# LayerNorm statistics of all row tiles in a pass of their own, ahead of the Q/K/V projections

### Which function is being tuned?

```python
def _layernorm(x, axis=-1, eps=1e-5):
    m = jnp.mean(x, axis=axis, keepdims=True)
    v = jnp.var(x, axis=axis, keepdims=True)
    return (x - m) / jnp.sqrt(v + eps)

# x: (8, 4096, 1024) f32; Wq, Wk, Wv: (1024, 128); Wo: (128, 1024)
# w_gate, w_up: (4096, 1024); w_down: (1024, 4096)
def _weight_quant(w):                      # ternary, one scale per matrix
    scale = 1.0 / jnp.clip(jnp.mean(jnp.abs(w)), 1e-05)
    return jnp.clip(jnp.round(w * scale), -1.0, 1.0) / scale
def _act_quant(x):                         # int8, one scale per row
    scale = 127.0 / jnp.clip(jnp.max(jnp.abs(x), axis=-1, keepdims=True), 1e-05)
    return jnp.clip(jnp.round(x * scale), -128.0, 127.0) / scale
def _bitlinear(x, w):
    return jnp.einsum('bsi,oi->bso', _act_quant(x), _weight_quant(w))

# causal attention of one head on layernorm(x), then the gated FFN, both with residual
x = x + softmax(causal(Q @ K.T * 128**-0.5)) @ V @ Wo     # Q, K, V from layernorm(x)
n = _layernorm(x)
x = x + _bitlinear(silu(_bitlinear(n, w_gate)) * _bitlinear(n, w_up), w_down)
```

### What does the change do?

The first stage becomes two passes over x. The first pass loads each tile (two buffers, x_st), puts its sum and sum of squares into column i of p0s1 and p0sq, and handles two pieces of FFN weights per tile. Then mean, variance, reciprocal deviation and bias of all 32 tiles are computed at once on 128x32 arrays. The second pass loads each tile of x again (three buffers), normalizes it into one of two buffers, and transposes and projects as before, with one piece of FFN weights per tile. The transposed tile still has one buffer.

```diff
+    p0s1 = sb("p0s1", [128, NT], F32)
+    p0sq = sb("p0sq", [128, NT], F32)
...
+    def emit_xload_p0(i):
+        par = i % 2
+        w = []
+        if i >= 2:
+            w += [('V', v_s1p0[i - 2]), ('S', s_sqa[i - 2])]
+        v = sc.op('g', (lambda i=i, par=par: (lambda e: e.dma_start(
+            out=x_st[par], in_=x_d[i * 128:(i + 1) * 128, :])))(), waits=w, inc='DGX%d' % par, n=16)
+        dg_x0[i] = ('DGX%d' % par, v)
+
+    def emit_xload_p1p(i):
+        par = i % 3
         if i >= 3:
-            w += [('S', s_lastx[i - 3]), ('V', v_s1[i - 3])]
+            w = [('S', s_lastx[i - 3])]
+        elif i < 2:
+            w = [('V', v_s1p0[NT - 2 + i]), ('S', s_sqa[NT - 2 + i])]
+        else:
+            w = []
...
-    def emit_p1_A(i):        # sum on VectorE, squares on ScalarE
...
-    def emit_p1_B1(i):       # mean, m2, variance: GpSimd, VectorE, GpSimd
...
-    def emit_p1_B2(i):       # sqrt, reciprocal, bias, then normalize: ScalarE, VectorE, GpSimd, ScalarE
...
+    ln1b = [nqh_sb[:, 0:1024], nqh_sb[:, 3072:4096]]
+
+    def emit_p1_geo(i, s_ln1, lb):
...
+        src_ln1 = ln1b[lb]
         for c in range(HC):
-            tt = sc.op('t', (lambda c=c, par=par: (lambda e: e.transpose(
-                psA[par][:, c * 128:(c + 1) * 128], ln1_sb[:, c * 128:(c + 1) * 128], ident)))(),
+            tt = sc.op('t', (lambda c=c, par=par, src_ln1=src_ln1: (lambda e: e.transpose(
+                psA[par][:, c * 128:(c + 1) * 128], src_ln1[:, c * 128:(c + 1) * 128], ident)))(),
                 waits=tw if c == 0 else (), inc='T')
+        t_tr[i] = tt
...
-    emit_xload_p1(0)
-    emit_xload_p1(1)
-    emit_xload_p1(2)
-    emit_p1_A(0)
-    emit_p1_A(1)
-    emit_p1_B1(0)
     w1_next = 0
+    emit_xload_p0(0)
+    emit_xload_p0(1)
     for i in range(NT):
-        s_ln1x = emit_p1_B2(i)
-        if i + 1 < NT:
-            emit_p1_B1(i + 1)
-        if i + 2 < NT:
-            emit_p1_A(i + 2)
-        emit_p1_geo(i, s_ln1x)
-        for _ in range(3):
+        par = i % 2
+        xs = x_st[par]
+        v_s1p0[i] = sc.op('v', (lambda xs=xs, i=i: (lambda e: e.reduce_sum(
+            p0s1[:, i:i + 1], xs, axis=AX)))(), waits=[dg_x0[i]], inc='V')
+        sw = [dg_x0[i]]
+        if i >= 1:
+            sw.append(('S', s_sqa[i - 1]))
+        s_sqa[i] = sc.op('s', (lambda xs=xs, i=i: (lambda e: e.activation(
+            ln_scr, xs, AF.Square, accum_out=p0sq[:, i:i + 1])))(), waits=sw, inc='S')
+        if i + 2 < NT:
+            emit_xload_p0(i + 2)
+        for _ in range(2):
             if w1_next < len(wpieces):
                 emit_w1_piece(w1_next)
                 w1_next += 1
+    sc.op('v', lambda e: e.drain())
+    vv = sc.op('v', lambda e: e.tensor_scalar(m_all, p0s1, INV_D, None, ALU.mult),
+               waits=[('S', s_sqa[NT - 1])], inc='V')
...
+    gg = sc.op('g', lambda e: e.tensor_mul(bm_all, m_all, rstd_all), waits=[('V', vv)], inc='G')
+    v_chain = sc.op('v', lambda e: e.tensor_scalar(bm_all, bm_all, -1.0, None, ALU.mult),
+                    waits=[('G', gg)], inc='V')
+    emit_xload_p1p(0)
+    emit_xload_p1p(1)
+    emit_xload_p1p(2)
+    for i in range(NT):
+        par3 = i % 3
+        lb = i % 2
+        xs = x3[par3]
+        sw = [dg_x1p[i], ('V', v_chain)]
+        if i >= 2:
+            sw.append(('T', t_tr[i - 2]))
+        s_ln1 = sc.op('s', (lambda xs=xs, i=i, lb=lb: (lambda e: e.activation(
+            ln1b[lb], xs, AF.Identity, scale=rstd_all[:, i:i + 1],
+            bias=bm_all[:, i:i + 1])))(), waits=sw, inc='S')
+        s_lastx[i] = s_ln1
+        if i + 3 < NT:
+            emit_xload_p1p(i + 3)
+        emit_p1_geo(i, s_ln1, lb)
+        if w1_next < len(wpieces):
+            emit_w1_piece(w1_next)
+            w1_next += 1
```

More of the change, by code:

```diff
@@ L161, in _build @@
     dg_attnw = ('DGA', sc.cnt['DGA'])
-    dg_x = [None] * NT
     s_lastx = [0] * NT
-    def emit_xload_p1(i):
+    dg_x0 = [None] * NT
+    dg_x1p = [None] * NT
+    v_s1p0 = [0] * NT
+    s_sqa = [0] * NT
+    t_tr = [0] * NT
+    def emit_xload_p0(i):
[7 more added lines that the diff above has]
+    def emit_xload_p1p(i):
         par = i % 3
-        w = []
         if i >= 3:
-            w += [('S', s_lastx[i - 3]), ('V', v_s1[i - 3])]
+            w = [('S', s_lastx[i - 3])]
[3 more added lines that the diff above has]
+            w = []
         v = sc.op('g', (lambda i=i, par=par: (lambda e: e.dma_start(
-            out=x3[par], in_=x_d[i * 128:(i + 1) * 128, :])))(), waits=w, inc='DGX%d' % par, n=16)
-        dg_x[i] = ('DGX%d' % par, v)
+            out=x3[par], in_=x_d[i * 128:(i + 1) * 128, :])))(), waits=w, inc='DPX%d' % par, n=16)
+        dg_x1p[i] = ('DPX%d' % par, v)
     wpieces = []
@@ L214, in _build @@
     v_evQ = [0, 0]; s_evK = [0, 0]; v_evV = [0, 0]
[L216 to L225, removed]
@@ L226, in _build @@
-    s_sd = [0] * NT
-    v_rstd = [0] * NT
-    g_bm = [0] * NT
-    def emit_p1_A(i):
[L231 to L245, removed]
@@ L247, in emit_p1_B1 @@
-    def emit_p1_B1(i):
[L248 to L263, removed]
@@ L265, in emit_p1_B2 @@
-    def emit_p1_B2(i):
[L266 to L290, removed]
@@ L292, in emit_p1_geo @@
-    def emit_p1_geo(i, s_ln1):
+    ln1b = [nqh_sb[:, 0:1024], nqh_sb[:, 3072:4096]]
+    def emit_p1_geo(i, s_ln1, lb):
         par = i % 2
@@ L342, in _build @@
                 w1_next += 1
+    sc.op('v', lambda e: e.drain())
+    vv = sc.op('v', lambda e: e.tensor_scalar(m_all, p0s1, INV_D, None, ALU.mult),
+               waits=[('S', s_sqa[NT - 1])], inc='V')
+    vv = sc.op('v', lambda e: e.tensor_scalar(p0sq, p0sq, INV_D, None, ALU.mult), inc='V')
+    gg = sc.op('g', lambda e: e.tensor_mul(var_all, m_all, m_all), waits=[('V', vv)], inc='G')
+    sc.op('v', lambda e: e.drain())
+    vv = sc.op('v', lambda e: e.tensor_sub(var_all, p0sq, var_all),
+               waits=[('G', gg)], inc='V')
+    ss = sc.op('s', lambda e: e.activation(var_all, var_all, AF.Sqrt, bias=eps_c),
+               waits=[('V', vv)], inc='S')
+    vv = sc.op('v', lambda e: e.reciprocal(rstd_all, var_all), waits=[('S', ss)], inc='V')
+    gg = sc.op('g', lambda e: e.tensor_mul(bm_all, m_all, rstd_all), waits=[('V', vv)], inc='G')
+    v_chain = sc.op('v', lambda e: e.tensor_scalar(bm_all, bm_all, -1.0, None, ALU.mult),
+                    waits=[('G', gg)], inc='V')
+    emit_xload_p1p(0)
[18 more added lines that the diff above has]
+            w1_next += 1
     while w1_next < len(wpieces):
```

### What does the profiler show before the change?

One profiled execution on the slowest core, in us unless ns is written; L12 is line 12 of the kernel. 1 busy time (PEld: TensorE's weight loads), 2 busy tenths in 40 slices (PEclk: granted clock), 3 DMA queues, 4 the chain that ended last, 5 costly groups with the idle time before them and its releaser, 6 DMA issues.

```text
span 2705.3 us, 25585 instructions; the slowest of 8 cores (2683.8 to 2705.3 us)
## 1 busy us (share of the span) xinstructions
PE 1707.8 (63%) x9618; PEld 882.0 (33%) x9618; DVE 943.4 (35%) x1433; ACT 812.3 (30%) x797; POOL 76.6 (3%) x200
## 2 busy tenths in 40 slices
PE   1333331322212577877877877778778766999999
PEld 1332221312200233433433333333334333444444
DVE  2334346422157434344344334334433430111111
ACT  2334346633322233333333333333333330000000
POOL 1111100000001000000000000000000000000000
PEclk9755555656655689989989989889889888999999
DMA  6666667533368201101101101101011025444443
GB/s 149 188 200 187 187 198 249 192 108 106 106 209 262 102 32 39 47 32 39 47 25 46 47 24 47 39 32 47 32 39 47 16 82 198 156 156 156 156 153 112
DMA packets 74602, 290.08 MB, mean 107 GB/s; under 512 B 10864, under 2 KB 12912, under 8 KB 62192
## 3 DMA queue, kind: packets, MB, share of 16 engines
q1 hardware_dynamic: 42416, 177.29, 21.9%
q10 hardware_dynamic: 19584, 76.55, 7.1%
q0 software_dynamic: 12480, 34.61, 4.2%
HBM read 212.93 MB, written 76.55 MB: 107 GB/s over the span
## 4 chain that ended last, share of the span: by engine, by line
PE 58%; DVE 12%; DMA 9%; issue 8%; ACT 8%; DVEq 2%; POOL 2%; ACTq 0%; POOLq 0%; SPq 0%
PE pb L793 18%; PE pb L800 17%; PE pb L939 16%; DMA wdqh<-wdq_st 5%; DVE h_sb L812 3%; ACT kres L810 3%; DMA x_st<-x 2%; DVE st_cols L817 1%; ACT nqh_sb L284 1%; ACT wdq_st L420 1%; PE pb L504 1%; PE pb L306 1%; PE pb L479 1%; DVEq L409 1%; DVE wsums L205 1%
## 5 line engine op out<-in xcount | busy, mean ns | idle before, releaser
L793 PE MATMUL pb<-wgq,qres 128*128 128x512 bf16 x2048 | 808.5, 395 | 287.2 <-DVE qres L776 252.7
L800 PE MATMUL pb<-wuq,qres 128*128 128x512 bf16 x2048 | 806.5, 394 | 0.0
L939 PE MATMUL pb<-wdq_sb,nqt_in 128*128 128x512 bf16 x2048 | 445.1, 381 | 21.2 <-DMA nqt_in<-nqh 21.2
L812 DVE SCALAR_TENSOR_TENSOR h_sb<-pb,st_cols,kres 128x1024 f32<-128x1024 f32 x128 | 164.3, 1284 | 736.6 <-ACT kres L810 736.6
L793 PEld LDWEIGHTS pb<-wgq,qres 128*128 128x128 bf16 x2048 | 207.1, 101 | 552.4 <-issue 333.8
L810 ACT ACTIVATE kres<-pb,st_cols 128x1024 f32<-128x1024 f32 x128 | 142.5, 1114 | 495.8 <-PE pb L800 328.3
L800 PEld LDWEIGHTS pb<-wuq,qres 128*128 128x128 bf16 x2048 | 205.8, 100 | 253.1 <-issue 34.0
L939 PEld LDWEIGHTS pb<-wdq_sb,nqt_in 128*128 128x128 bf16 x2048 | 200.9, 98 | 265.2 <-issue 25.3
L504 PE MATMUL pb<-qres,kres 128*128 128x128 bf16 x528 | 52.0, 258 | 241.2 <-ACT pt L522 226.8
L870 ACT ACTIVATE nqh_sb<-h_sb,konst 128x4096 bf16<-128x4096 f32 x32 | 118.7, 3708 | 215.5 <-DVE h_sb L868 215.5
L949 DVE SCALAR_TENSOR_TENSOR out_sb<-pb,c_all,x_in 128x512 f32<-128x512 f32 x32 | 24.0, 751 | 430.5 <-PE pb L939 430.5
(11 more groups left out here) (155 smaller groups left out, 1444.8 us busy)
## 6 DMA issues: line engine op xcount, KB each, us to landing
nqh<-nqt_sb ACTq DMA_DIRECT2D x32, 1024.0 KB, 3.9
nqt_in<-nqh SPq DMA_DIRECT2D x32, 1024.0 KB, 5.3
x_st<-x POOLq DMA_DIRECT2D x38, 512.0 KB, 6.5
x_st<-x1h SPq DMA_DIRECT2D x32, 512.0 KB, 3.2
x_in<-x1h SPq DMA_DIRECT2D x32, 512.0 KB, 6.9
y<-out_sb ACTq DMA_DIRECT2D x32, 512.0 KB, 7.0
wstage<-x POOLq DMA_DIRECT2D x26, 512.0 KB, 6.5
nqh_sb<-wdt SPq DMA_DIRECT2D x19, 512.0 KB, 6.2
```

The costliest lines, as they stand in the source:

```text
L793: tt = sc.op('t', (lambda c=c, o0=o0, gb=gb, half=half, par=par: (lambda e: e.matmul(gb[:, half * 512:(half + 1) * 512], xqTb[par][:, c * ...
L800: tt = sc.op('t', (lambda c=c, o0=o0, ub=ub, half=half, par=par: (lambda e: e.matmul(ub[:, half * 512:(half + 1) * 512], xqTb[par][:, c * ...
L812: v_stt_q[(i, qtr)] = sc.op('v', (lambda qtr=qtr, ub=ub, i=i: (lambda e: e.scalar_tensor_tensor(h_sb[:, qtr * 1024:(qtr + 1) * 1024], ub, ...
L939: tt = sc.op('t', (lambda c=c, half=half, par=par: (lambda e: e.matmul(dps[par][:, half * 512:(half + 1) * 512], nqt_in[par][:, c * 128:(c ...
```

### What were the times without the change?

| | before |
|---|---|
| time, median of 3 runs (us) | 2702.36 |
| lowest and highest run (us) | 2700.91, 2851.75 |
| the profiled execution: its own time (us) | 2706.86 |
| the profiled execution: span of its slowest core (us) | 2705.3 |
| TensorE busy | 1707.8 us, 63% |
| VectorE busy | 943.4 us, 35% |
| ScalarE busy | 812.3 us, 30% |
| GpSimd busy | 76.6 us, 3% |
| HBM read, written (MB) | 212.93, 76.55 |
| first scale computation starts (end of the first stage, us) | 377.25 |
| DMA, 50 to 100 us | busy share 0.69, 189 GB/s |
| DMA, 100 to 200 us | busy share 0.68, 192 GB/s |
| DMA, 380 to 420 us (weights loaded again, four buffers of 1024 KB) | busy share 0.87, 277 GB/s |

### What happened to the run time?

Slower: a run takes 1.7% more time than it did.

The changed kernel takes 2749.58 us (median of 9 runs) against 2702.12 us before (median of 10). The ratio is 1.0174, 95% interval 1.0161 to 1.0188: slower by 1.7%, 47 us; the ratio leaves out executions in which a whole die ran slower. I had forecast 2790 us with a range from 2750, so the direction is right, the size is half of what I said, and the time lies just under the range.

A forecast was written before the change was run, and what follows sets the result against it. The prediction took the first stage to be bound by a latency chain and the new statistics pass by weight-buffer turn-round. It summed 2702 - 120 + 195 + 12 to about 2790 us, range 2750 to 2845.

The forecast's parts named there:

- the stage is a chain of latencies and the whole of it lies on the path to the end: First stage: bound by latency, not an engine, normalizations 11.0 us apart; all on the end's path, because attention waits for it.
- the prediction's chain: First stage, one tile: normalization, transposes, copy, projections, evacuations and weight sums into the next tile's statistics; old loop 10.93 us.
- the second normalized buffer would buy little: Second pass: ScalarE still executes tile i's K evacuation before normalizing tile i+1; 6.4 us from normalization to that evacuation's end.
- a tile would take 7.1 us: Second pass: 6.4 us plus a 1.2 us weight sum every other tile; 228 us in all, some 120 us saved.
- the first pass would take 6.1 us a tile, 195 us: New statistics pass, covered by nothing while TensorE idles: 5.8 us a tile by buffer turn-round, 6.1 with contention, 195 us.
- the turn-round: First pass, weight buffer: 6.9 us to landing, 1.2 summing, about 0.6 issue and semaphores; 5.8 us a tile with three buffers.
- 5% for contention: First pass: allowance for contention that took the estimate from 5.8 to 6.1 us a tile.
- 277 GB/s was the best rate to be had: First pass transfers: 277 GB/s, the best rate in the table, gives 5.7 us a tile for three 512 KB pieces.
- 12 us for the batched statistics and the first reload of x: Between the passes: batched chain and first reload of x, queued behind it on GpSimd (6.9 us), add about 12 us.
- The way to a time within 2% that the prediction named: Both passes: statistics at 5 us a tile, second pass at 6.5 with weight sums hidden, 2733 us; within 2% chance 0.11.

### Why the direction was right and the size was not

**The main cause of the measured loss.** The first pass is time that nothing covers: for 174.5 us TensorE does nothing while x and two thirds of the weight pieces are read, and another 6.6 us go by until the first reloaded tile is normalized. That puts the first normalization at 204.3 us instead of 29.6, 174.7 us later. What follows it until the first scale computation shrinks only from 347.6 us (29.63 to 377.25) to 221.0 (204.33 to 425.33), by 126.6. The difference is 48.1 us on the slowest core of the profile (42.3 in the mean of the eight cores), and the medians differ by 47.5. Runs on the chip split this loss. With only the statistics in a pass of their own and all weight pieces left in the projection loop, the kernel took 2728.7 us in one execution, 24.4 more than the 2704.3 of the kernel before beside it. Moving two of three weight pieces into the first pass accounts for the other half, 20.9 us. With x left out of the first pass instead, the kernel took 2707.0 us, also in one execution, so reading x there costs 42.6, of which 15.2 are the wait for the first tile.

**Point by point.**

- *That the stage is a chain of latencies and the whole of it lies on the path to the end*: right for the kernel before, where all transfers together are 2.4% of the slowest core's chain of waits from 30 to 377 us. With the statistics out of the loop and the weights left in it, a tile took 2.05 to 2.5 us less than 10.93. Moving two of three weight pieces out as well took off another 1.6 to 2.0. This second part was not the weight sums alone, as the prediction's chain had it: with the weights left in, 39 to 47% of the chain were transfers into one staging buffer.
- *That the second normalized buffer would buy little, because ScalarE executes the K evacuation of tile i before it normalizes tile i+1, and a tile would take 7.1 us*: right. It took 6.88 us, and the second pass with its tail gave back 126.6 us where the prediction had 120. Emitting the next normalization first, with nothing else changed, brought a tile down to 3.66 us and the kernel to 2648.2 us, 2.1% under the kernel before (interval of the ratio 0.9746 to 0.9831).
- *That the first pass would take 6.1 us a tile, 195 us*: this is the step that failed, a mis-sized term. It took 5.45 us a tile, 174.5 us. The kind of bound was right: buffers that turn round, and not the bytes. With eight buffers in place of five it took 4.89 us a tile and the kernel 2731.4 us, and with the weights alone in the pass three buffers moved only 239 GB/s. The chain of the pass ran for 60% through transfers of weights and for 19.5% through those of x, which the sum left aside. But the turn-round was priced too high. I took 6.9 us to landing, 1.2 of summing and 0.6 of issue; measured were 6.6 to 7.0 us to landing, which already contain the issue, 1.2 of summing, and under 0.1 from the end of a sum to the next issue (8.2 us for three pieces, 2.72 each). That is 5.45 us a tile where the sum had 5.8, worth 11.1 us. On top of it I had put 5% for contention that no row showed, another 9.4.
- *That 277 GB/s was the best rate to be had*: wrong. It was the mean of a window that held pauses: within 380 to 420 us single slices of 1 us read 0 and others over 400 GB/s. The first pass moved 283 GB/s with five buffers and 307 with eight.
- *12 us for the batched statistics and the first reload of x*: 6.6 us. The eight small operations took 2.5 us (197.7 to 200.2) and the load 4.2 until normalization started.
- *The start of the new pass*: overlooked. The new pass starts at 23.2, 6.4 us before the old loop's first normalization at 29.6, and the sum did not credit them. The old loop spent 4.6 of them on the statistics of the first tile, which had arrived at 25.0 (the line below, from the timeline of the kernel before). The other 1.8 us are a first tile that arrived earlier in the profile of the changed kernel; no run says why.

```profile
25.00 2.49 DVE L237 TENSOR_REDUCE st_cols<-x_st 128x1 f32<-128x1024 f32 x2 [22.47 <-DMA x_st<-x]
```

These four terms make up the miss in the first stage of the slowest core: 20.5 for the pass (195 - 174.5), 5.4 for the reload, 6.4 for the start and 6.6 for the second pass are 38.9 us, and 87 - 38.9 is the 48.1 us measured. The way to a time within 2% that the prediction named, a first pass at 5 us a tile and a second at 6.5, was half of what happened: 5.45 and 6.88 gave a ratio of 1.0174, and the chance of 0.11 for it was too small. The range was built around the sum without asking which of its terms were padded, and all four erred to the same side.

### What carries over to other kernels?

A pass that takes work out of a latency chain is paid in full where nothing runs beside it, so compare its whole length with what the chain gives back, tile by tile; here 181 us went in. Before a stage is split, look at the order in which each in-order engine executes: one operation that waits for the end of tile i, emitted ahead of the first operation of tile i+1, takes away nearly all that a second buffer could give (6.88 us a tile here, and 3.66 in the other order). When a turn-round is summed from rows, check that the time to landing doesn't already hold the issue, and take a rate from slices in which the buffers were kept full. Read the stage on every core before a few microseconds are explained: here its growth was 36.6 us on one core and 48.1 on another.

### What did the runs show that I had not expected?

- Closing TensorE's gaps gained twice. With the next normalization emitted first, order alone made a tile 4.5 to 5.2 us long, and then the matmuls went from 0.106 us apart to 0.055, and a tile to 3.4 us (243.56 to 250.41 for two). Before they did, TensorE had been busy 7.10 of 10 us. In the changed kernel, busy 22.00 of 40 us, and in the kernel before, busy 33.57 of 100 us, the slowest core's matmuls never left the slow level in this stage. The second gain did not hold throughout: on the slowest core of the reordered kernel the clock fell back near 270 us and again near 310, with tiles of up to 5.2 us (271.37 to 276.55), and its mean was 3.66 us a tile. On the three cores where it did not fall back the mean was 3.42. The Trainium skill, TensorE: Matmul & The Clock Gate, section Part 1: The HAM clock gate, gives 106 to 107 ns and 55 to 56 ns between 128-column matmuls for the two levels; by these figures the traces agree.
- The granted clock in the profile did not show the rise. In the first stage it reads 1.00 for the changed kernel with matmuls at 0.115 us each and 1.00 for the reordered one at 0.061, and in the kernel before it falls from 1.00 to 0.50 near 110 us while the matmuls stay at 0.117 us (15.93 us for 136 between 50 and 100 us; 33.57 for 288 between 100 and 200). On core 5 of the changed kernel it reads 0.50 from 250 to 270 us with 11.19 us for 96 matmuls, the same 0.117 us. The fall near 270 us in the reordered kernel stands in both, 0.50 and 0.111 us a matmul. The spacing of equal matmuls is the safer reading, and means of the granted clock over a whole core are not comparable between these kernels. The same page and section of the Trainium skill warns that recorded clock events are unreliable; by that warning this case agrees.
- Weights and x share the transfers well: alone in the first pass the weights took 146.7 us and x took 94.9, 241.6 in sum, and together they took 174.5.
